# Cross-attention's maxima subtracted by a second one-row product, with wide maxima and its first rows made in the block before

## The chip, the cores and the metric

The kernel runs on one NeuronCore of a Trainium2 chip. Its time is device microseconds of one execution of the whole program; lower is better. It holds three blocks one after another: self-attention (`block_a`), cross-attention (`block_b`) and a mixture-of-experts feed-forward (`block_c`). The residual stream X (4096 tokens by 256, f32) stays in SBUF through all three. The change is in `block_b`, with two small pieces at the end of `block_a`.

## What is computed

```python
x = x + self_attention(layernorm(x))          # block_a
x = x + cross_attention(layernorm(x), ctx)    # block_b, gamma times
x = x + mixture_of_experts(layernorm(x))      # block_c

def cross_attention(q, k, v, gamma):          # x: (64, 64, 256), ctx: (64, 64, 256)
    B, Dq, Lq = q.shape                       # 64 sequences, 64 rows, 256 positions
    h, dq, dv = 8, 8, 8                       # 8 heads of depth 8; v = k = ctx
    qk = einsum('bhdq,bhdl->bhql', qh, kh) / sqrt(dq)
    sm = softmax(qk, axis=-1)
    ret = einsum('bhql,bhdl->bhdq', sm, vh)
    return gamma * ret
```

The 64 tokens of a sequence are the channels (8 heads of 8), and the 256 features are both the queries and the keys. So a sequence has 8 heads, each with a 256 by 256 matrix of scores over a depth of only 8.

## The kernel before

Each of the five engines runs its own instruction list in order, and semaphores alone couple them. No scheduler is involved: the order is the order of the code.

**Steps.** Half a sequence, four heads, is a step `s` (128 steps). A loop body holds 8 steps (`t` = 0 to 7). The four heads of a step lie in the four strips of 32 partitions of `yst` (queries, f16) and `kst` (keys, f16). In a strip the 24 rows are high and low f16 parts, so that one product of 32 rows gives full precision; row 24 of a strip (`MAXROW`) has a second use, below.

**What happens to a step.** Three steps ahead (`AHEAD`), TensorE computes every head's scores with queries on partitions into `B[0]` and `B[1]` in turn (L1039), and VectorE takes the maxima over keys, one reduction of 128x512 for each head (L968). TensorE transposes the 4 columns of maxima for each half of the queries into 4 partitions of `B[2]` (`transpose_max`, L1076), ScalarE copies them negated to `mrow` (L914), and a small transfer issued by ScalarE (L918) puts that row into partition row 24 of each strip of `yst`, which meets a row of constants in `kst`. When the step's turn comes, TensorE computes the scores again with keys on partitions (L1054) into one of three banks, `B[3]` to `B[5]`, chosen by `TURN`: the product itself then holds score minus maximum. ScalarE takes exponentials of 128x512 (L938). TensorE multiplies with the values in f32 (`products`, L1068), four strips of columns side by side, into `B[6]`, and after each half of the products issues six filling products with the identity (`keep_busy`, L1027) whose result nobody reads. Every second step ScalarE copies the numerators (L924) and TensorE transposes them (L1084, four products of 128 columns) into `B[7]`, from which VectorE divides (L974, L979); every fourth step a pair of sequences is transposed back (L1090) and added to X (L985).

**TensorE's order in a step.** For head index k = 0 to 3: two halves, each a maxima product of step s + 3 and a score product of step s (which uses another strip, `ORDER`). After k = 1 come the transposes of maxima, products and filling; after k = 2 the transposes of numerators (odd steps) or outputs (every fourth step), between k = 2 and k = 3; after k = 3 products and filling.

**Queries.** A pair of sequences is one X tile. VectorE takes its statistics (L85, L88), GpSimd the reciprocal deviation (L94, L96), VectorE writes the normalised rows to `y` (L100), SyncE stores them to DRAM (L793) and reads them back three times over in another arrangement (`stack_y`, L801, four transfers), and GpSimd splits them to f16 (L839, L841). At the block's start this is done for pairs 0, 1 and 2 before anything else; all of it waits for `cst_in`, the arrival of `gamma` and `mask`.

**End of block_a.** Its last pass over a group of four tiles has no next group to normalise, so statistics, deviation and normalisation are skipped there (`if not last`).

## Time and profile before

| | us |
|---|---|
| median of 3 runs (1662.73 to 1671.38) | 1668.56 |
| profiled execution | 1652.45 |
| its span, first to last instruction | 1650.5 |
| block_b's first product to last score product | 750.8 to 1237.3 |

The profile is one execution on the slowest (here the only) core. Its page gives busy time by engine, by line and in 40 slices; further views list the instructions of a window in order of time, who waited for whom, and busy time by window. PE is TensorE's products, PEld its loads of weights (they overlap products), DVE VectorE, ACT ScalarE, POOL GpSimd, SPq the issue of transfers by SyncE. A product is shown longer than it occupies the array, because its last columns drain while the next one streams. So for TensorE the distance from one start to the next is the cost, not the duration.

### The profile page before, as it was taken

How to read it: one execution, taken by the hardware profiler on the slowest of the kernel's cores; microseconds unless marked ns; L12 is line 12 of the kernel's file. 1: busy time of each engine (PE TensorE's matmuls, PEld its weight loads, DVE VectorE, ACT ScalarE, POOL GpSimd, SP SyncE). 2: the span in 40 equal slices, each digit the busy share in tenths (PEclk: the TensorE clock that was granted, in tenths of full speed). 3: DMA queues.
4: the chain of work that ended last, by engine and by line, in shares of the span. 5: the costliest groups of instructions: out<-in, count | busy, mean ns of one | idle time of the engine just before them, and what ended most of it. 6: DMA issues, size and time to landing. Idle time of an engine off the chain costs nothing. (4 is left out here: it accounts for less than half of the span.)

```text
span 1650.5 us, 41775 instructions
## 1 busy us (share of the span) xinstructions
PE 1502.6 (91%) x14015; PEld 883.7 (54%) x14015; DVE 1141.1 (69%) x2463; ACT 858.4 (52%) x1733; POOL 839.2 (51%) x950
## 2 busy tenths in 40 slices
PE   6999999999999999966999999999996997999998
PEld 3575757575666657552434444444443554666655
DVE  6757475756656575726888888888877985666643
ACT  4444434352534344433777777777774441555532
POOL 2342524251524334257677777777744675343463
PEclk9999999999999999986999999999998999999999
DMA  8662100000000000002333333333400122443287
GB/s 331 297 298 111 56 15 0 0 0 0 0 0 0 0 0 0 1 31 77 99 105 83 96 105 97 89 102 93 108 23 13 61 82 90 122 118 109 80 151 167
DMA packets 57957, 132.45 MB, mean 80 GB/s; under 512 B 7823, under 2 KB 42511, under 8 KB 57071
## 3 DMA queue, kind: packets, MB, share of 16 engines
q1 hardware_dynamic: 41914, 104.65, 19.7%
q0 software_dynamic: 14928, 26.36, 6.3%
q8 instruction: 53, 0.87, 0.2%
q10 hardware_dynamic: 1024, 0.26, 0.1%
q14 instruction: 38, 0.31, 0.1%
HBM read 104.64 MB, written 62.16 MB: 101 GB/s over the span
## 5 line engine op out<-in xcount | busy, mean ns | idle before, releaser
L968 DVE TENSOR_REDUCE b_mx<-b_bank 128x2 f32<-128x512 f32 x512 | 338.5, 688 | 70.3 <-PE b_bank L1039 66.2
L938 ACT ACTIVATE b_pr<-b_bank 128x512 f32<-128x512 f32 x512 | 294.4, 596 | 111.6 <-PE b_bank L1054 106.6
L232 POOL TENSOR_TENSOR a_pr<-a_pr,a_sm 128x512 f32<-128x512 f32 x64 | 65.4, 1044 | 323.9 <-DVE a_sm L440 323.9
L1039 PE MATMUL b_bank<-b_kst,b_yst 32*128 32x256 f16 x1024 | 170.9, 278 | 57.3 <-POOL b_yst L841 21.4
L416 DVE TENSOR_TENSOR a_qcs<-a_bank,a_tabq 128x512 f32<-128x512 f32 x256 | 162.5, 681 | 86.0 <-PE a_bank L107 85.9
L1054 PE MATMUL b_bank<-b_yst,b_kst 32*128 32x256 f16 x1024 | 170.1, 276 | 0.0
L1068 PE MATMUL b_bank<-b_pr,b_vst 128*32 128x256 f32 x2048 | 165.2, 395 | 0.3 <-ACT b_num L924 0.3
L238 POOL TENSOR_TENSOR a_at<-a_a,a_at 128x512 f16<-128x512 f32 x128 | 146.6, 1167 | 35.4 <-ACT a_at L327 35.4
L105 PE MATMUL a_bank<-a_wh,a_at 128*128 128x256 f16 x512 | 140.1, 274 | 0.0
L106 PE MATMUL a_bank<-a_wl,a_at 128*128 128x256 f16 x512 | 139.6, 273 | 0.0
L107 PE MATMUL a_bank<-a_wh,a_at 128*128 128x256 f16 x512 | 139.6, 273 | 0.0
L1039 PEld LDWEIGHTS b_bank<-b_kst,b_yst 32*128 32x128 f16 x1024 | 53.2, 92 | 150.6 <-issue 61.3
L1341 POOL DMA_INDIRECT y_parts<-c_z,c_destu x71 | 68.3, 962 | 114.9 <-ACT c_z L1483 114.5
L573 PE MATMUL a_bank<-a_qcs,a_kt 128*64 128x256 f32 x1024 | 117.6, 382 | 0.0
L319 ACT ACTIVATE a_a<-a_bank 128x512 f32<-128x512 f32 x128 | 69.5, 597 | 75.2 <-PE a_bank L605 75.2
L1027 PE MATMUL b_bank<-ident 128*32 128x256 f16 x1524 | 101.3, 275 | 0.0
L105 PE MATMUL a_bank<-a_xth,a_wh 128*128 128x512 f16 x256 | 97.5, 381 | 2.4 <-DVE a_kmul L403 1.7
L107 PE MATMUL a_bank<-a_xth,a_wl 128*128 128x512 f16 x256 | 97.0, 379 | 0.0
L106 PE MATMUL a_bank<-a_xtl,a_wh 128*128 128x512 f16 x256 | 97.0, 379 | 0.0
L573 PEld LDWEIGHTS a_bank<-a_qcs,a_kt 128*64 128x64 f32 x1024 | 70.6, 137 | 43.9 <-issue 11.5
L224 POOL TENSOR_TENSOR a_kext<-a_kmul 128x512 f32<-128x512 f32 x32 | 41.5, 1298 | 85.9 <-DVE a_kmul L403 85.9
L1027 PEld LDWEIGHTS b_bank<-ident 128*32 128x32 f16 x1524 | 56.5, 98 | 51.5 <-issue 2.0
(207 smaller groups left out, 3704.2 us busy)
## 6 DMA issues: line engine op xcount, KB each, us to landing
z_slots<-in_pad SPq DMA_DIRECT2D x7, 4356.0 KB
b_c<-in_ctxS SPq DMA_DIRECT2D x32, 512.0 KB, 6.7
b_y<-y_rows SPq DMA_DIRECT2D x128, 96.0 KB
c_z<-z_slots SPq DMA_DIRECT2D x71, 132.0 KB
x_res<-y_parts POOLq DMA_DIRECT2D x16, 512.0 KB, 6.4
b_wst<-in_wC SPq DMA_DIRECT2D x14, 512.0 KB, 7.4
a_at<-in_wA SPq DMA_DIRECT2D x10, 512.0 KB, 7.1
z_slots<-in_pad SPq DMA_DIRECT2D x1, 4488.0 KB
```

Source lines behind the costliest of these rows:

```text
L105: nc.tensor.matmul(out, stat[0], mov[0], start=start, stop=False)
L106: nc.tensor.matmul(out, stat[0], mov[1], start=False, stop=False)
L107: return nc.tensor.matmul(out, stat[1], mov[0], start=False, stop=stop)
L238: nc.gpsimd.tensor_tensor(head_cols(aTl, kv, p), pair_cols(a32[:, p]), head_cols(aTh, kv, p), ALU.subtract).then_inc(a_lo, 1)
L416: ins = nc.vector.tensor_tensor(qCS[:, kv % 2, c, r].rearrange("p (b l) -> p b l", l=L), q, table, ALU.mult)
L573: ins = nc.tensor.matmul(B[2 + u][rows, pp * 256:(pp + 1) * 256], kT[:, p, kv, c, rows], qCS[:, kv % 2, c, :, p * P + 64 * s:p * P + 64 * ...
L938: nc.scalar.activation(pr[:, 4 * (t % 2) + ORDER[k], :], B[3 + TURN[t % 2][k]][:, :], ACT.Exp, scale=1.0 / (S_Y * S_C * float(np.sqrt(XD)) ...
L968: nc.vector.tensor_reduce(out=mx[:, t % 4, k::XJ].unsqueeze(2), in_=B[k % 2][:, :].rearrange("p (t l) -> p t l", t=2), axis=AX.X, op=ALU.m ...
L1027: nc.tensor.matmul(B[2][32 * j:32 * j + 32, c * Q:(c + 1) * Q], fill[:, 32 * j:32 * j + 32], fill[:, :], start=True, stop=True)
L1039: ins = nc.tensor.matmul(B[k % 2][:, q * Q:(q + 1) * Q], yst[rows, r, h, q * P:(q + 1) * P], kst[rows, r, h * Q:(h + 1) * Q], start=True, ...
L1054: ins = nc.tensor.matmul(B[3 + TURN[t % 2][k]][:, l * Q:(l + 1) * Q], kst[rows, r, h * Q + l * P:h * Q + (l + 1) * P], yst[rows, r, h, :], ...
L1068: ins = nc.tensor.matmul(B[6][32 * j:32 * j + 32, h * Q:(h + 1) * Q], vst[:, par, l, v, XJ * h + j, :], pr[:, 4 * (t % 2) + j, l * Q:(l + ...
```

## The change

- The row of maxima is no longer transferred into `yst`. `mrow` becomes 128 partitions wide, and each score product is followed by a second product into the same PSUM columns: `pick` (constants, one row) as weights and the strip's row of `mrow` as the moving operand, of contraction depth 1. ScalarE's 128 small transfers and the waits on them go; scores wait for `m_row` instead.
- To have each head's maxima in partition 0, 32, 64 or 96 after the transpose, `mx` is spread to 128 columns, so the transposes have 128x128 weights.
- The filling products go.
- Maxima are wide: two heads' scores lie in a tensor of two banks (`M[0]`, `M[1]`), and one reduction of 128x1024 takes both. All maxima products of a step are issued at k = 0 and k = 2.
- Scores have two banks, `S[0]` and `S[1]`, instead of three. Transposes of maxima, numerators and outputs share the bank `R`, with new waits between them. Transposes of numerators and outputs move behind k = 3, ahead of the products.
- First rows: the last pass of `block_a` takes statistics of tiles 0 to 3, normalises tiles 0 and 1 and stores them to `y_dram`; `block_b` begins with reading them back and normalises only pair 2 itself.

```diff
@@ block_a
+            for p in range(2):
+                sp.wait_ge(xhat_ok, GT * GROUPS + p + 1)
+                sp.dma_start(y_dram[p].rearrange("r s q -> s r q"), xhat[:, p, :]).then_inc(y_out, 16)
+            sp.wait_ge(y_out, 32)
...
-                if not last:
-                    used = (xhat_ok, GT * i + GT)
-                    ln_rstd(... ln_rs, SETUP, waits=[used])
+                used = (xhat_ok, GT * i + GT)
+                ln_rstd(... ln_rs, SETUP, scale=S_Y if last else 1.0, waits=[used])
                 out_lo(HKV - 2, 1)
...
-                if not last:
-                    ln_statistics(nc, dve, tiles(i + 1), mv, stats, ln_st, ln_mv, i + 1, SETUP)
+                if last:
+                    dve.wait_ge(x_new, GT)
+                ln_statistics(nc, dve, tiles(0 if last else i + 1), mv, stats, ln_st, ln_mv, i + 1, SETUP)
                 pT_lo(HKV - 1)
+                if last:
+                    dve.wait_ge(ln_rs, i + 2)
+                    for j in range(2):
+                        ln_normalise(nc, dve, tiles(0)[j], xhat[:, j, :], mv, rstd, j, xhat_ok)
@@ block_b
-        mx = sb("mx", [P, 4, 8])
-        mrow = sb("mrow", [XJ, 4, Q], F16)
+        mx = sb("mx", [P, 4, 2, P])
+        mrow = sb("mrow", [P, 4, Q], F16)
+        pick = sb("pick", [P, P], F16)
...
-            def insert_max(s, t):
-                act.wait_ge(m_row, s + 1)
-                act.dma_start(yst[MAXROW:P:32, t // 2 % RING, t % 2, :], mrow[:, t % 4, :]).then_inc(m_in[t % 4], 16)
...
-                nc.vector.tensor_reduce(out=mx[:, t % 4, k::XJ].unsqueeze(2), in_=B[k % 2][:, :].rearrange("p (t l) -> p t l", t=2),
+                nc.vector.tensor_reduce(out=mx[:, t % 4, :, 64 * k:64 * k + 64:32].rearrange("p q j -> p j q").unsqueeze(3),
+                                        in_=M[k][:, :, :].rearrange("p (j q) l -> p j q l", j=2), axis=AX.X, op=ALU.max).then_inc(m_red, 1)
...
-                ins = nc.tensor.matmul(B[3 + TURN[t % 2][k]][:, l * Q:(l + 1) * Q], kst[rows, r, h * Q + l * P:h * Q + (l + 1) * P],
-                                       yst[rows, r, h, :], start=True, stop=True)
+                out, row = S[k % 2][:, l * Q:(l + 1) * Q], slice(32 * ORDER[k], 32 * ORDER[k] + 1)
+                nc.tensor.matmul(out, kst[rows, r, h * Q + l * P:h * Q + (l + 1) * P], yst[rows, r, h, :], start=True, stop=False)
+                ins = nc.tensor.matmul(out, pick[row, :], mrow[row, t % 4, :], start=False, stop=True)
...
                     for k in range(XJ):
-                        if more:
-                            maxima_bank(i, t + AHEAD, k)
+                        maxima = more and k % 2 == 0
+                        if maxima:
+                            maxima_bank(i, t + AHEAD, k // 2)
                         scores_bank(s, t, k)
...
                         if k == 1 and max_comes(t, first, last):
                             pe.wait_ge(m_row, s - 1 + AHEAD)
+                            if t % 2 == 0 and not (first and t < 4):
+                                pe.wait_ge(r_ok, 4 * i + (t - 4) // 2 + 1)
+                            if t % 4 == 3 and not (first and t < 7):
+                                pe.wait_ge(x_new, 2 * i + (t - 7) // 4 + 1)
                             transpose_max(s - 1 + AHEAD, (t - 1 + AHEAD) % UN)
-                        if k % 2 == 1 and not (first and t == 0):
-                            products(i if t else i - 1, (t - 1) % UN, k // 2)
-                            keep_busy()
-                        if k == 2 and (divides or outputs):
+                        if k == 3 and (divides or outputs):
+                            pe.wait_ge(m_row, s + AHEAD if max_comes(t, first, last) else SEQS * XS)
...
+                        if k % 2 == 1 and not (first and t == 0):
+                            products(i if t else i - 1, (t - 1) % UN, k // 2)
```

TensorE's rows of the second half of an odd step, k = 2 to the end, in program order. Before (L1039 maxima, L1054 scores, L1084 transposes of numerators, L1068 products, L1027 filling):

```order
1246 L1039 MATMUL b_bank<-b_kst,b_yst 128x256
1247 L1054 MATMUL b_bank<-b_yst,b_kst 128x256
1248 L1039 MATMUL b_bank<-b_kst,b_yst 128x256
1249 L1054 MATMUL b_bank<-b_yst,b_kst 128x256
1250 L1084 MATMUL b_bank<-ident,b_num 128x128 x4
1251 L1039 MATMUL b_bank<-b_kst,b_yst 128x256
1252 L1054 MATMUL b_bank<-b_yst,b_kst 128x256
1253 L1039 MATMUL b_bank<-b_kst,b_yst 128x256
1254 L1054 MATMUL b_bank<-b_yst,b_kst 128x256
1255 L1068 MATMUL b_bank<-b_pr,b_vst 32x256 x4
1256 L1027 MATMUL b_bank<-ident 32x256 x6
```

The same half step after (L1029 maxima, L1044 scores, L1045 the second product, L1074 transposes of numerators, L1058 products):

```order
1212 L1029 MATMUL b_max<-b_kst,b_yst 128x256 x2
1213 L1044 MATMUL b_sc<-b_yst,b_kst 128x256
1214 L1045 MATMUL b_sc<-b_mrow,b_pick 128x256
1215 L1029 MATMUL b_max<-b_kst,b_yst 128x256 x2
1216 L1044 MATMUL b_sc<-b_yst,b_kst 128x256
1217 L1045 MATMUL b_sc<-b_mrow,b_pick 128x256
1218 L1044 MATMUL b_sc<-b_yst,b_kst 128x256
1219 L1045 MATMUL b_sc<-b_mrow,b_pick 128x256
1220 L1044 MATMUL b_sc<-b_yst,b_kst 128x256
1221 L1045 MATMUL b_sc<-b_mrow,b_pick 128x256
1222 L1074 MATMUL b_tr<-ident,b_num 128x128 x4
1223 L1058 MATMUL b_out<-b_pr,b_vst 32x256 x4
```

Four second products came in, six filling ones went, and the transposes moved from between the heads to behind them.

VectorE's rows at the seam of the blocks. Before (from the last rows of `block_a` on):

```order
259 L450 SCALAR_TENSOR_TENSOR a_pt<-a_bank,a_pt 128x512 x2
260 L497 SCALAR_TENSOR_TENSOR x_res<-a_bank,x_res 128x256 x4
261 L112 UNCONDITIONAL_BRANCH
262 L953 UNCONDITIONAL_BRANCH
263 L85 BN_STATS b_stats<-x_res 128x6
264 L88 BN_AGGR b_mv<-b_stats 128x2
265 L100 TENSOR_SCALAR b_y<-x_res,b_mv,b_rstd 128x256
```

After:

```order
259 L85 BN_STATS a_stats<-x_res 128x6 x4
260 L88 BN_AGGR a_mv<-a_stats 128x2 x4
261 L453 SCALAR_TENSOR_TENSOR a_pt<-a_bank,a_pt 128x512 x2
262 L100 TENSOR_SCALAR a_xhat<-x_res,a_mv,a_rstd 128x256 x2
263 L505 SCALAR_TENSOR_TENSOR x_res<-a_bank,x_res 128x256 x4
264 L112 UNCONDITIONAL_BRANCH
265 L947 UNCONDITIONAL_BRANCH
266 L980 MEMSET b_mx 128x1024
267 L981 MEMSET b_pick 128x128
268 L85 BN_STATS b_stats<-x_res 128x6
269 L88 BN_AGGR b_mv<-b_stats 128x2
270 L100 TENSOR_SCALAR b_y<-x_res,b_mv,b_rstd 128x256
```

The statistics and normalisations of tiles 0 and 1 moved ahead of the seam; two memsets came in behind it.

## Rows read from the trace of the kernel before

**Rows 1.** Busy by window: PE, PEld, DVE, ACT, POOL, clock, DMA share, GB/s.
```profile
762.00:1238.00 476.00, 441.63 (x6143) 195.89 (x6146) 402.66 (x807) 363.59 (x715) 341.47 (x421) 0.98 0.32 89
```
**Rows 2.** Tile view, score products: ns min/median/max, first and last start.
```profile
L1054 PE MATMUL b_bank<-b_yst,b_kst x1024: 267/277/417, 762.6 to 1237.3; 32*128 32x256 f16 x171
```
**Rows 3.** Groups by line: reductions, exponentials, the copy of maxima.
```profile
L968 DVE TENSOR_REDUCE b_mx<-b_bank 128x2 f32<-128x512 f32 x512 | 338.5, 688 | 70.3 <-PE b_bank L1039 66.2
L938 ACT ACTIVATE b_pr<-b_bank 128x512 f32<-128x512 f32 x512 | 294.4, 596 | 111.6 <-PE b_bank L1054 106.6
...
L914 ACT ACTIVATE b_mrow<-b_bank 4x256 f16<-4x256 f32 x128 | 45.8, 358 | 38.1 <-PE b_bank L1076 38.1
```
**Rows 4.** TensorE in order of time, an odd step (start, duration, instruction).
```profile
1075.06 0.28 PE L1039 MATMUL b_bank<-b_kst,b_yst 32*128 32x256 f16 x1 [0.91 <-DMA b_yst<-b_mrow]
...
1075.31 0.27 PE L1054 MATMUL b_bank<-b_yst,b_kst 32*128 32x256 f16 x1
1075.51 0.38 PE L1076 MATMUL b_bank<-ident,b_mx 128*4 128x128 f32 x2
1075.82 0.64 PE L1068 MATMUL b_bank<-b_pr,b_vst 128*32 128x256 f32 x8
1076.28 0.39 PE L1027 MATMUL b_bank<-ident 128*32 128x256 f16 x6
1076.61 0.28 PE L1039 MATMUL b_bank<-b_kst,b_yst 32*128 32x256 f16 x1
...
1076.73 0.27 PE L1054 MATMUL b_bank<-b_yst,b_kst 32*128 32x256 f16 x1
1076.93 0.66 PE L1084 MATMUL b_bank<-ident,b_num 128*128 128x128 f32 x4
1077.52 0.28 PE L1039 MATMUL b_bank<-b_kst,b_yst 32*128 32x256 f16 x1
```
**Rows 5.** The same view: transposes of outputs; a second load in one strip.
```profile
1072.60 0.44 PE L1090 MATMUL b_bank<-ident,b_ret 128*128 128x128 f32 x2
...
1072.97 0.28 PE L1039 MATMUL b_bank<-b_kst,b_yst 32*128 32x256 f16 x1
...
1076.62 0.09 PEld L1039 LDWEIGHTS b_bank<-b_kst,b_yst 32*128 32x128 f16 x1
```
**Rows 6.** Who waited for whom, 762 to 1238 (us, times, longest).
```profile
PEld b_bank L1039 <- ACT b_pr L938: 25.2, 77, 1.3
...
PE b_bank L1039 <- DVE b_mx L968: 18.3, 44, 1.0
...
PE b_bank L1039 <- DMA b_yst<-b_mrow: 12.4, 17, 1.6
```
**Rows 7.** Order of time by engine, the seam: PE, DVE, SP, POOL.
```profile
729.41 0.27 PE L107 MATMUL a_bank<-a_wh,a_at 128*128 128x256 f16 x1
750.77 0.61 PE L1039 MATMUL b_bank<-b_kst,b_yst 32*128 32x256 f16 x4 [21.08 <-POOL b_yst L841]
...
733.80 0.18 DVE L88 BATCH_NORM_AGGREGATE b_mv<-b_stats 128x2 f32<-128x6 f32 x1 [2.91 <-DMA b_mask<-in_maskB]
...
740.01 2.94 SPq L801 DMA_DIRECT2D b_y<-y_rows  x4
...
748.78 0.70 POOL L839 TENSOR_SCALAR b_hm<-b_y,b_mask 128x512 f16<-128x512 f32 x1 [4.39 <-issue]
```
**Rows 8.** The end of block_a in order of time: DVE, then POOL.
```profile
714.99 1.29 DVE L450 SCALAR_TENSOR_TENSOR a_pt<-a_bank,a_pt 128x512 f16<-128x512 f32 x2 [3.94 <-ACT a_pt L304]
...
717.02 2.27 POOL L238 TENSOR_TENSOR a_at<-a_a,a_at 128x512 f16<-128x512 f32 x2 [2.40 <-ACT a_at L327]
```
**Rows 9.** Busy by window, columns as rows 1: half clock, mostly half, full.
```profile
744.00:765.00 21.00, 8.51 (x46) 1.87 (x46) 9.82 (x16) 2.42 (x6) 15.20 (x20) 0.50 0.33 92
...
856.00:864.00 8.00, 7.62 (x72) 2.87 (x70) 4.27 (x10) 3.64 (x8) 5.47 (x9) 0.57 0.44 122
864.00:872.00 8.00, 7.84 (x120) 3.38 (x110) 7.46 (x15) 6.53 (x14) 5.09 (x6) 1.00 0.28 71
```

121 lines of the change are left out of this document (55 added, 66 removed).

## The prediction

> **What bounds the kernel now.** I read the busy times of the stage first, then TensorE in order of time, then who waited for whom. The 128 steps take from 762.6 to 1237.3 us, 474.7 us or 3.71 us a step [rows 2]. No engine is full: TensorE 442 of 476 us, VectorE 403, ScalarE 364, GpSimd 341 [rows 1]. The reader is to see that TensorE's order, not one engine's total, makes the step. Its own list, without waits, is read from start to start [rows 4, 5]:
>
> - k = 0 and 1 together, first start to last: 0.25 (75.06 to 75.31). The two products of a pair lie in different strips and start together, so a pair costs one slot of 0.12.
> - last score to transposes of maxima 0.20, transposes to products 0.31, products to filling 0.46, filling to k = 2 0.33.
> - k = 2: 0.12. Then 0.20 to the transposes, 0.59 until k = 3 with numerators (76.93 to 77.52), 0.37 with outputs (72.60 to 72.97); k = 3 0.12, 0.20 to the products, 0.79 through products and filling to the next step.
>
> A step without late transposes is 0.25 + 0.20 + 0.31 + 0.79 + 0.25 + 0.20 + 0.79 = 2.79; an odd one 0.25 + 0.20 + 0.31 + 0.79 + 0.12 + 0.20 + 0.59 + 0.12 + 0.20 + 0.79 = 3.57; one with outputs 3.35. Four steps hold one of the first, two odd, one with outputs: 13.28, or 3.32 a step. So 3.71 - 3.32 = 0.39 us a step, 50 us in all, is waiting: for reductions that free a maxima bank (18.3 us), for exponentials (25.2), for the inserted row (12.4, as the 0.91 us at 1075.06) [rows 4, 6].
>
> **The change, part by part.**
>
> *Filling out.* Now products and filling take 0.46 + 0.33 = 0.79 until the next kind of product starts. Products alone: their columns have streamed after 0.46, when the filling could start; a change of tile shape then costs about 0.10, since filling rows of 0.11 lead to k = 2 after 0.33 = 2 x 0.11 + 0.11 [rows 4]. So 0.56, saving 0.23 twice, 0.46 us a step.
>
> *Second products in.* Eight more a step of 256 columns. Unlike maxima and scores, a score product and its second product use the same strip and the same bank, and the code issues them back to back. Same-strip neighbours in the trace are two maxima halves, 0.12 apart. A floor is 0 (a product in another strip starts 0.01 later), a ceiling 0.12 plus an unhidden load of 0.09 [rows 5]. I take 0.12, the only same-strip row, so k = 0 and 1 become score, second, score, second, in strip 2, then the same in strip 3, whose first starts beside the last of strip 2: 0.36 + 0.01 + 0.36 = 0.73 instead of 0.25. The wide maxima (two strips at once) lie beside these and cost nothing. k = 2 and 3 likewise 0.73.
>
> *Transposes.* Maxima with 128-column weights cost as outputs do: 0.37 to the next kind instead of 0.31. Behind k = 3, late transposes need one change of shape less.
>
> The new list: 0.73 + 0.20 + 0.37 + 0.56 + 0.73 + 0.20 + 0.56 = 3.35 for a step without late transposes, 3.94 odd (+ 0.59), 3.72 with outputs. Four steps 14.95, or 3.74 a step. **TensorE's own work alone now equals what the step takes with all its waits.**
>
> *What else could be late.* Wide maxima: bank `M[0]` is free a whole step before it is needed, so the reductions' waits at k = 0 and 2 go. Two reductions of 1024 cost between 2 x 0.66 x 2 = 2.64 us (no saving) and half of that (only fixed cost); VectorE's 403 us / 128 = 3.15 a step is under 3.74 either way. The inserted row's wait goes. ScalarE has 364 / 128 = 2.84 a step of shown work. Its place in a step: first exponential at 0.36 + 0.28 + 0.06 = 0.70, ends at 1.30, 1.90, the copy of maxima 2.26 [rows 3], then (k = 2 starts at 1.86, full at 2.50) 3.16 and 3.76. TensorE needs the bank of exponential 0 at 1.86, of 1 at 2.23, of 2 at the next step's 0, of 3 at its 0.37. After the shortest step, 3.35, that last is 3.72 against 3.76: a wait of 0.1 once in four steps. The new waits on `R` (the divide's end before an even step's transposes, the sum's end before every fourth): the divide ends near 4.2 (second reduction 3.5, three small operations), the transposes come at 3.94 + 0.93 = 4.87; the sum ends near 4.0, they come at 3.72 + 0.93 = 4.65. Queued behind such a wait would be products and scores, so ScalarE too, but there is slack of 0.6. With the 0.1: 3.76 a step, against 3.71: **+6 us**.
>
> *First rows.* TensorE stands from 729.41 to 750.77. The chain: SyncE reads the rows back at 740.01, GpSimd has them at 748.78, 8.8 us later [rows 7]. What is ahead of 740.01 goes into block_a; the read back then waits only for the mask, here at 733.80. So it starts at 733.9 and TensorE at 744.7: **-6.1 us**. It could be less if the context loads issued just ahead of it slow the read; nothing excludes one or two us. In block_a the statistics (eight small operations, four of them like the 0.18 us one at 733.80 [rows 7]) fall into VectorE's idle 3.94 us before 714.99, and the deviation, two operations on four columns, into GpSimd's 2.40 before 717.02 [rows 8]. TensorE runs on there with earlier work, so both are hidden; without that cover each would cost what it lasts, at most these 3.94 and 2.40 us.
>
> *At half clock.* Block_b starts at half clock (granted 0.50 of the full 2.4 GHz up to 765, after the steps began at 762.6 [rows 2, 9]). With more columns in TensorE's list the first steps, at that clock, cost an estimated 1 us more, and the prologue's three serial rounds about 0.4.
>
> Sum: +6 - 6.1 + 1.4 = **+1.4 us**. Against the profiled execution: 1652.45 becomes 1653.9; the median of the runs, 1668.56, is 1% above that execution, and I carry the difference over: **1670 us**. I call within 0.5% (8.3 us) the same, about what a measurement of this kernel can tell.
>
> **Rivals.**
>
> *B, slower: waits stay.* TensorE's in-order list has waited 0.39 a step until now, and the two score banks are a tighter coupling than three were: a late exponential now stops TensorE two groups later. For it: 25.2 us of such waits already [rows 6]. Against it: the slack worked out above at three of four places. It decides where exponential 3 ends after the next step's 0.37; each 0.1 late in every step is 13 us. I price it at 0.25 a step: +32 us, 1702.
>
> *C, slower: the clock.* At a mean clock of 0.57 TensorE did 72 products in 8 us, in the next 8 us 120 [rows 9]. So half clock runs this stage at 0.6 of its pace. If it held for all of the stage, that is 475 x (120/72 - 1) = +317 us; it decides the sign from some 21 us of half clock (0.4 x 21 = 8.3). Against it: TensorE will wait less than now, not more. I price a fifth of the stage, +63 us, 1732. The Trainium skill (TensorE: Matmul & The Clock Gate, Part 1) says that only busy time keeps the full clock; by it the new list, with hardly a gap, would keep it.
>
> *D, slower: loads in one strip do not hide.* Then each of some 14 same-strip successors costs the load's 0.09 more: 1.26 us a step, +161 us, 1831. The row against it: in one strip the second load starts at 1076.62, 0.01 after the first product, and the product follows 0.12 after the first [rows 4, 5]. The Trainium skill (TensorE: Matmul & The Clock Gate, Part 3, The mechanism) states that loads overlap products in flight only when the row group differs; by that rule this rival would hold, and the row speaks against it, though it shows only one such pair in a row.
>
> *E, faster: my list is too dear.* Slots of 0.107 (256 columns at 2.4 GHz) rather than 0.12 take 12 x 0.013 = 0.16 off a step, and with changes of shape a little cheaper 0.2: 3.56, or -20 us against now, with the start -25: 1645.
>
> *F, much faster: second products are free.* TensorE's list is then 2.8, and ScalarE and VectorE bound at about 3.2: -65 us and the start, 1598. It needs same-strip products to overlap, which no row shows. It is also what would be seen if the change did not do what it says and the products were dropped.
>
> **Chances.** Forecast 0.42 (its own range 1662 to 1678), B 0.20, C 0.05, D 0.06, E 0.22, F 0.05. Faster by over 0.5%: E and F, 0.27. Same 0.42. Slower: B, C, D, 0.31. The range leaves out C, D and F and some of B: 1640 to 1706.
>
> **What would show it.** In the profile after: TensorE's first product of block_b near 744.7, and score groups whose first and last starts lie 0.73 apart, second products 0.12 behind their scores (D: 0.2; F: 0.01). Steps of 3.35, 3.94, 3.72, 3.94 with hardly a wait in front of them (B: waits on the exponentials at k = 1 or 3 in most steps). VectorE waiting for TensorE and not the other way round. The granted clock at 1.0 in nearly all windows of the stage after its start (C: many at 0.5). The forecast is wrong if TensorE's list is bound by something it does not show now, such as the weights' loads, or if the sum of the list is met but the start's 6 us are not.

## The result, and the profile after

| | before | after |
|---|---|---|
| median us, 4 runs each (lowest to highest) | 1668.13 (1662.73 to 1671.38) | 1618.53 (1606.22 to 1640.79) |
| ratio, 95% interval | | 0.969 (0.9641 to 0.9738) |
| profiled execution, its span | 1652.45, 1650.5 | 1606.22, 1604.2 |
| first score product to last | 474.7 | 434.9 (755.8 to 1190.7) |
| us a step | 3.71 | 3.40 |

Faster by 3.1%, 21 us below the low end of the forecast range. The ratio leaves the run of 1640.79 us out as a slow one; e11 below shows that such runs are the kernel's own.

Of the 46.3 us between the two profiled executions, 39.8 are the steps (474.7 to 434.9) and 6.8 are the start of the first score product (762.6 to 755.8). Behind the last score product both kernels need the same 413.

Busy by window, after, columns as [rows 1]: the stage, its undisturbed middle, and three short stretches at its start.

```profile
755.00:1192.00 437.00, 431.99 (x5646) 217.12 (x5650) 373.12 (x557) 354.07 (x715) 341.28 (x422) 0.98 0.35 96
800.00:1150.00 350.00, 346.81 (x4596) 174.79 (x4592) 309.79 (x464) 288.13 (x582) 294.71 (x364) 1.00 0.39 107
757.00:763.00 6.00, 4.99 (x44) 2.50 (x46) 3.63 (x5) 3.44 (x7) 4.88 (x8) 0.50 0.43 127
763.00:769.00 6.00, 6.00 (x58) 1.96 (x51) 3.55 (x3) 3.14 (x7) 4.29 (x5) 0.50 0.00 0
769.00:775.00 6.00, 6.00 (x84) 3.14 (x80) 4.94 (x9) 4.80 (x11) 2.98 (x3) 0.98 0.01 3
```

TensorE has gone from 93% to 99% busy, as the prediction's list wanted, but in a shorter step: the list was costed too dear. (A step is the time from one step's first score product to the next one's.) In order of time, after, two groups of two heads (start, duration, instruction):

```profile
1001.56 0.28 PE L1029 MATMUL b_max<-b_kst,b_yst 32*128 32x256 f16 x2
1001.57 0.30 PE L1044 MATMUL b_sc<-b_yst,b_kst 32*128 32x256 f16 x2
1001.68 0.27 PE L1029 MATMUL b_max<-b_kst,b_yst 32*128 32x256 f16 x2
1001.69 0.29 PE L1045 MATMUL b_sc<-b_mrow,b_pick 1*128 1x256 f16 x2
1001.80 0.29 PE L1044 MATMUL b_sc<-b_yst,b_kst 32*128 32x256 f16 x2
1001.91 0.29 PE L1045 MATMUL b_sc<-b_mrow,b_pick 1*128 1x256 f16 x2
1002.13 0.44 PE L1066 MATMUL b_tr<-ident,b_mx 128*128 128x128 f32 x2
1002.50 0.64 PE L1058 MATMUL b_out<-b_pr,b_vst 128*32 128x256 f32 x8
1003.07 0.28 PE L1029 MATMUL b_max<-b_kst,b_yst 32*128 32x256 f16 x2
1003.08 0.28 PE L1044 MATMUL b_sc<-b_yst,b_kst 32*128 32x256 f16 x1
1003.19 0.27 PE L1029 MATMUL b_max<-b_kst,b_yst 32*128 32x256 f16 x2
1003.20 0.27 PE L1045 MATMUL b_sc<-b_mrow,b_pick 1*128 1x256 f16 x1
1003.31 0.27 PE L1044 MATMUL b_sc<-b_yst,b_kst 32*128 32x256 f16 x1
1003.42 0.27 PE L1045 MATMUL b_sc<-b_mrow,b_pick 1*128 1x256 f16 x1
1003.44 0.28 PE L1044 MATMUL b_sc<-b_yst,b_kst 32*128 32x256 f16 x1
1003.56 0.27 PE L1045 MATMUL b_sc<-b_mrow,b_pick 1*128 1x256 f16 x1
1003.67 0.27 PE L1044 MATMUL b_sc<-b_yst,b_kst 32*128 32x256 f16 x1
1003.78 0.27 PE L1045 MATMUL b_sc<-b_mrow,b_pick 1*128 1x256 f16 x1
1003.98 0.64 PE L1058 MATMUL b_out<-b_pr,b_vst 128*32 128x256 f32 x8
```

The second group is the prediction's 0.73: one head's four products, then the other's (1003.08 to 1003.78 = 0.70). The first is not. At 1001.57 two score products start together. They are one of each head, since each strip's next follows 0.11 or more later, and in the code three products of the first head lie between them; its second product, one of these, starts only at 1001.69. **A later head's product starts beside an earlier head's where its bank is free.** The whole takes 0.34. What "free" means can be read group by group over the stage: where the exponential that frees the second head's bank ended 0.05 us or more before the group's first score, the second head starts 0.02 behind the first (k = 0 of places 0, 4 and 7 of the loop, k = 2 of place 5, medians); where it ended 0.25, 0.30 or 0.38 after it, the second head starts 0.31, 0.36 or 0.43 behind. Over the stage, the medians of first to last start are 0.36 to 0.51 for k = 0 and 1 at six of the eight places of the loop, 0.65 and 0.78 at the other two (mean 0.48), and 0.37 to 0.71 for k = 2 and 3 (mean 0.54).

Who waited for whom, after, 755 to 1192 (us, times, longest):

```profile
PEld b_max L1029 <- ACT b_pr L934: 85.5, 207, 0.6
ACT b_pr L934 <- PE b_sc L1045: 72.3, 135, 1.6
DVE b_mx L961 <- PE b_max L1029: 48.3, 118, 1.8
```

No wait for the maxima row is left, and the longest row of waits for reductions is down from 24.6 us (loads; 18.3 for products [rows 6]) to 6.1. TensorE's loads now wait for the exponential that frees one of two banks. Groups by line, after, answering to [rows 3]:

```profile
L961 DVE TENSOR_REDUCE b_mx<-b_max 128x4 f32<-128x1024 f32 x251 | 305.2, 1224 | 50.0 <-PE b_max L1029 48.3
L934 ACT ACTIVATE b_pr<-b_sc 128x512 f32<-128x512 f32 x512 | 278.2, 597 | 77.5 <-PE b_sc L1045 72.3
```

A reduction of 1024 took 1224 ns, against 2 x 688 for two of 512. And the seam, in order of time by engine (PE, DVE, SP, POOL), answering to [rows 7]:

```profile
730.20 0.27 PE L107 MATMUL a_bank<-a_wh,a_at 128*128 128x256 f16 x1
744.56 0.62 PE L1029 MATMUL b_max<-b_kst,b_yst 32*128 32x256 f16 x8 [14.10 <-POOL b_yst L846]
...
734.50 0.18 DVE L88 BATCH_NORM_AGGREGATE b_mv<-b_stats 128x2 f32<-128x6 f32 x1 [1.66 <-DMA b_mask<-in_maskB]
...
734.54 2.98 SPq L808 DMA_DIRECT2D b_y<-y_rows  x4
...
742.53 0.69 POOL L844 TENSOR_SCALAR b_hm<-b_y,b_mask 128x512 f16<-128x512 f32 x1 [0.97 <-issue]
```

TensorE stands for 14.36 us instead of 21.36, and starts at 744.56; 744.7 was forecast.

### The profile page after: what moved, and what is told of

The parts are those of the page before. It is cut to its first block and busy times, and to the rows that moved or that the text cites. A ratio compares the mean times of both kernels' runs of the same rounds, so it can differ in the third digit from the quotient of the medians.

```text
span 1604.2 us, 39849 instructions
## 1 busy us (share of the span) xinstructions
PE 1490.8 (93%) x13515; PEld 904.6 (56%) x13515; DVE 1110.7 (69%) x2213; ACT 848.2 (53%) x1733; POOL 837.1 (52%) x948
## 5 line engine op out<-in xcount | busy, mean ns | idle before, releaser
L961 DVE TENSOR_REDUCE b_mx<-b_max 128x4 f32<-128x1024 f32 x256 | 311.0, 1224 | 56.3 <-PE b_max L1029 54.6
L934 ACT ACTIVATE b_pr<-b_sc 128x512 f32<-128x512 f32 x512 | 278.2, 597 | 77.5 <-PE b_sc L1045 72.3
L1044 PE MATMUL b_sc<-b_yst,b_kst 32*128 32x256 f16 x1024 | 172.1, 276 | 0.0
L1045 PE MATMUL b_sc<-b_mrow,b_pick 1*128 1x256 f16 x1024 | 170.4, 273 | 0.0
L1058 PE MATMUL b_out<-b_pr,b_vst 128*32 128x256 f32 x2048 | 165.4, 396 | 0.2 <-ACT b_num L921 0.2
L1029 PE MATMUL b_max<-b_kst,b_yst 32*128 32x256 f16 x1024 | 101.0, 279 | 15.4 <-POOL b_yst L846 14.1
L1029 PEld LDWEIGHTS b_max<-b_kst,b_yst 32*128 32x128 f16 x1024 | 28.7, 93 | 121.3 <-ACT b_pr L934 85.5
L292 ACT ACTIVATE a_st<-a_bank 128x512 f32<-128x512 f32 x64 | 38.3, 599 | 84.3 <-PE a_bank L581 84.3
```

The source lines that it names most:

```text
L934: nc.scalar.activation(pr[:, 4 * (t % 2) + ORDER[k], :], S[k % 2][:, :], ACT.Exp, scale=1.0 / (S_Y * S_C * float(np.sqrt(XD)))).then_inc(e ...
L961: nc.vector.tensor_reduce(out=mx[:, t % 4, :, 64 * k:64 * k + 64:32].rearrange("p q j -> p j q").unsqueeze(3), in_=M[k][:, :, :].rearrange ...
L1029: ins = nc.tensor.matmul(M[k][:, 2 * (j % 2) + q, :], yst[rows, r, h, q * P:(q + 1) * P], kst[rows, r, h * Q:(h + 1) * Q], start=True, sto ...
L1044: nc.tensor.matmul(out, kst[rows, r, h * Q + l * P:h * Q + (l + 1) * P], yst[rows, r, h, :], start=True, stop=False)
L1045: ins = nc.tensor.matmul(out, pick[row, :], mrow[row, t % 4, :], start=False, stop=True)
L1058: ins = nc.tensor.matmul(O[32 * j:32 * j + 32, h * Q:(h + 1) * Q], vst[:, par, l, v, XJ * h + j, :], pr[:, 4 * (t % 2) + j, l * Q:(l + 1) ...
```

## The experiments

All runs are compared with the kernel before on the same chip (medians 1664.5 to 1667.7). "Half clock" is the time within the stage (first to last score product of the profiled execution) at a granted 0.50; a step "at full clock" is the mean over steps that lay wholly outside it. Both are of the profiled execution alone, which need not be the median one; the table at the end of this section has its time beside the median.

**Parts undone.** e1, the first rows back in block_b:

```diff
-            for p in range(2):
-                sp.wait_ge(xhat_ok, GT * GROUPS + p + 1)
-                sp.dma_start(y_dram[p].rearrange("r s q -> s r q"), xhat[:, p, :]).then_inc(y_out, 16)
...
+            for p in range(3):
+                statistics(p)
+                normalise(p, p % 2)
```

> The changed kernel with its first rows made inside block_b again, as before the change; all else as changed. Theory: the two parts are independent, and the first rows were worth what the traces show at the seam, TensorE idle for 21.4 us before the change and 14.4 us after it. So 7 us slower than the changed kernel (about 1626 against 1618.5 in the medians), the steps unchanged at 3.40 us each. Rival: part of the faster steps comes from the earlier start (the clock rises earlier); then the 128 steps also take longer than the 435 us of the changed kernel.

Measured 1635.45 (1619.88 to 1644.97), ratio 0.9789 (0.9708 to 0.9869). That is 12 us over the changed kernel on the same chip (e11) and 17 over its first median, where 7 were expected. In the profiled execution (1644.97, the slowest of the four) the stage began at 762.9 instead of 755.8, its steps at full clock took 3.36 as after, and 96 us of it lay at half clock, against 16.8 in the profile of after. The spread that the clock makes is larger than the 7 us, so this run does not price the first rows; e12, later, has them alone.

e2, the kernel before without its filling products:

```diff
-                            keep_busy()
```

> The kernel before with the filling products left out and nothing else changed. Theory: TensorE's own list is 0.46 us a step shorter, but the step then hangs on the narrow reductions, the exponentials and the inserted row, so only a part comes out: 15 to 25 us faster than before (1643 to 1653), steps of about 3.55 us. Rival A, filling was all that was in the way: 3.40 us a step, 40 us faster. Rival B, filling held the clock up: the granted clock falls to half in several windows of the stage, and the kernel is slower than before.

Measured 1670.09, ratio 1.0021 (0.9991 to 1.0051): the same. The stage had 16 stretches of half clock, 122 us in all, where before had 2 and 15.2 us. At full clock a step took 3.64, against 3.69 before, so only 0.05 of the 0.46 us came even there: TensorE's waits grew in its place, for the row from 12.4 to 24.7 us and for reductions from 18.3 to 29.9. The longer half clock took those 6 us (0.05 x 128) back. So the filling was no mere cost of 0.46 us a step. The theory missed; of rival B the half clock came and the slower time did not.

e3, the transfer in place of the second products:

```diff
+                act.dma_start(yst[MAXROW:P:32, t // 2 % RING, t % 2, :], mrow[0:P:32, t % 4, :]).then_inc(m_in[t % 4], 16)
...
-                ins = nc.tensor.matmul(out, pick[row, :], mrow[row, t % 4, :], start=False, stop=True)
```

> The changed kernel with the row of maxima transferred into the queries' tile again by ScalarE's queue, and no second products; wide maxima, two score banks, no filling and early first rows stay. Theory: strips work side by side, so the second products cost 0.23 us in each of two groups where nothing waits, and ScalarE's exponentials two banks back end most groups anyway; leaving them out gains at most 0.1 to 0.2 us a step, and the wait for the inserted row gives back 12 to 20 us: within 10 us of the changed kernel either way. Rival, the second products are a dear part of the list (0.36 us in each group, as I forecast): 40 us faster than the changed kernel.

Measured 1640.22 (1635.15 to 1650.23), ratio 0.9838 (0.9781 to 0.9896), 22 us above after: 23 stretches of half clock (108 us), a step of 3.62 at full clock, and the row waited for again. Neither the theory (within 10 us of after) nor the rival (40 us faster) holds:

```profile
PE b_max L1039 <- DMA b_yst<-b_mrow: 36.2, 28, 2.3
```

**Strips side by side?** e4 keeps all and changes which strips meet, so that scores share theirs with the maxima:

```diff
-        ORDER = (2, 3, 0, 1)
+        ORDER = (0, 1, 2, 3)
```

> The changed kernel with ORDER = (0, 1, 2, 3): the scores of k = 0 and 1 lie in the strips in which the maxima products issued with them lie, instead of in the other two. Theory, a strip is a queue of its own: the maxima halves and the two heads' products take 6 slots in each of two strips, so first to last start of a group is 0.6 us where nothing waits, against 0.37 in the changed kernel; 0.24 us twice a step, some of it under waits for exponentials: 25 to 55 us slower than the changed kernel. Rival, products start strictly in program order and only neighbours overlap: 0.97 us a group against 0.73. Rival, strips do not matter: no change.

Measured 1947.30, ratio 1.17 (1.163 to 1.176). A group took 1.04 us (999.82 to 1000.86), five slots of 0.21 at half clock, as the theory of one queue for each strip has it (0.6 at full clock); the rival's 0.97 at full clock would be about 1.9 here. But the size was nobody's: the whole stage, 772.5 us, ran at half clock, and past its first steps TensorE did not pause in it. Busy by window, e4:

```profile
800.00:1150.00 350.00, 350.00 (x2557) 146.68 (x2555) 177.45 (x262) 163.77 (x323) 163.01 (x203) 0.50 0.21 59
```

**What sets the gain?** e5, narrow reductions from the same four maxima banks:

```diff
-                                        in_=M[k][:, :, :].rearrange("p (j q) l -> p j q l", j=2), axis=AX.X, op=ALU.max).then_inc(m_red, 1)
+                for j in (2 * k, 2 * k + 1):
+                    nc.vector.tensor_reduce(out=mx[:, t % 4, :, 32 * j:32 * j + 1],
+                                            in_=M[k][:, 2 * (j % 2):2 * (j % 2) + 2, :], axis=AX.X, op=ALU.max).then_inc(m_red, 1)
```

> The changed kernel with the width of the reductions alone undone: the same four maxima banks, but four reductions of 128 x 512 a step in place of two of 128 x 1024. From the two profiles the narrow form costs 338.5 us over the stage and the wide one 311.0, so VectorE's work rises from 373 to some 400 us of a stage of 437. Theory (VectorE is not what bounds; TensorE's strips and the exponentials are): 1618 to 1627 us, within 0.5% of the changed kernel. Rival (the wide reduction is where the gain came from, since TensorE's first maxima wait 48 us in all for reductions): the whole 27 us come back, 1640 to 1650.

Measured 1748.19 (1662.80 to 1795.96): both expectations missed. The profiled run, the fastest, had 139 us of half clock; its step at full clock was 3.42, against 3.36 after.

e6, four score banks, two single maxima banks:

```diff
-                    pe.wait_ge(e_exp, g - 1)
+                    pe.wait_ge(e_exp, g - 3)
```

> The changed kernel with four score banks instead of two and, to make room for them, two single maxima banks with narrow reductions (as before). An exponential may then end two groups later before TensorE waits for it. Theory (the two score banks couple TensorE to ScalarE: 85.5 us of weight loads end behind an exponential in the changed kernel): these waits fall below 30 us, but maxima now wait for the narrow reductions as before (about 50 us), so 1600 to 1625 us. Rival (wide maxima carry the gain, the banks are enough): 1635 to 1665, near the kernel before. If the clock falls to half for more than 20 us of the stage, this would add to either.

Measured 1824.08 (1773.48 to 1845.14), both expectations missed, with 604 us of the stage at half clock. Nothing is learnt of the banks from that.

e7 leaves the subtraction of the maxima out of the computation:

```diff
-                ins = nc.tensor.matmul(out, pick[row, :], mrow[row, t % 4, :], start=False, stop=True)
```

> The changed kernel without the second products: the scores go to the exponential without their maxima subtracted (the maxima, their transposes and copies are still worked out, but nothing reads them), so eight products a step are left out. The kernel with the transfer in place of second products ran at 1640, 22 us over the changed kernel. Theory 1 (that loss is the clock: without second products TensorE is idle more and half clock comes back in short stretches): half clock in ten or more places of the stage, a step of 3.4 to 3.8, 1620 to 1645 us. Theory 2 (that loss is the wait for the inserted row, 33 us): no row is waited for here and 0.46 us a step of TensorE's list is gone, so 1575 to 1600 us.

Measured 1588.55 (1588.03 to 1592.11), ratio 0.9543 (0.9517 to 0.957), as theory 2 had it. A step takes 3.27 at full clock, and past the start no half clock comes, with TensorE less busy than in any other kernel of this stage but e3:

```profile
800.00:1150.00 350.00, 303.40 (x3894) 121.13 (x3891) 312.96 (x477) 295.43 (x602) 302.20 (x374) 1.00 0.38 109
```

e8 doubles each second product by one with a row of zeros:

```diff
+                nc.tensor.matmul(out, pick[row, :], none[row, :], start=False, stop=False)
```

> The changed kernel with each second product doubled by one that adds a row of zeros: eight more products a step. If each strip works off its own queue beside the other (theory), a group of two heads with six products per strip takes 0.60 first to last instead of 0.37, at most 0.46 us a step or 59 us in all, less what the waits for exponentials (85 us of weight loads behind them) absorb: 1635 to 1680 us. If groups are serial (the prediction's list), 0.92 us a step or 118 us: 1700 to 1740. If second products cost nothing, within 0.5% of the changed kernel, 1610 to 1627.

Measured 2054.89, ratio 1.2332 (1.2301 to 1.2364), slower than all three expectations, with half clock for all 878.9 us of the stage. Its groups say how far strips run ahead. In order of time, e8, the score products of one group:

```profile
1001.28 0.39 PE L1046 MATMUL b_sc<-b_yst,b_kst 32*128 32x256 f16 x1
...
1001.47 0.42 PE L1047 MATMUL b_sc<-b_none,b_pick 1*128 1x256 f16 x1
1001.68 0.42 PE L1048 MATMUL b_sc<-b_mrow,b_pick 1*128 1x256 f16 x1
1001.69 0.39 PE L1046 MATMUL b_sc<-b_yst,b_kst 32*128 32x256 f16 x1
...
1002.73 0.42 PE L1048 MATMUL b_sc<-b_mrow,b_pick 1*128 1x256 f16 x1
```

The second head's strip joins only at the third slot, 0.41 after the first; the group takes 7 slots from first start to last (1.45) where six a strip side by side would take 5. The bank isn't what holds it: the exponential that frees it ended 0.2 to 1.3 us before each group (medians by place). In the code five products of the first head lie ahead of the second's here, three in the kernel after. When the second head starts (1001.69), one of the five has started and the next starts beside it (1001.68), so it runs ahead of three, as it does after: the running ahead has a reach.

**Is it the idle start?** e9 fills TensorE's wait at the seam and in the prologue; e10 does so with e5's reductions; e11 is after once more; e13 puts second products alone into the kernel before.

```diff
+                for _ in range(n):
+                    nc.tensor.matmul(O[:, 0:Q], fill[:, 0:P], fill[:, :], start=True, stop=True)
...
+            warm(112)
             pe.wait_ge(m_init, 2)
...
+                warm(18)
                 transpose_max(s, s)
```

> The changed kernel with filling products at the start of block_b only: 112 products of 128 x 256 that nothing reads, issued while TensorE stands from 731 to 744.6 us, and 18 ahead of each of the three prologue transposes. Theory (the spread of the changed kernel's runs, 1606 to 1641 us, is how long TensorE stays at half clock after its idle start): the granted clock stays at 1.0 through the start, the stage's first steps run at the full pace, and all runs lie within 10 us of each other, at 1590 to 1606. The half clock of 735.1 to 769.2 in the profile had 13 us of stage in it, so at least 5 us go. Rival (the spread comes from elsewhere, and half clock is set by something in the steps): median within 0.5% of the changed kernel's, the same spread, or slower by up to 5 us where the filling is in the way.

> The kernel with narrow reductions from four maxima banks, with the same filling at the start as the run before. Without filling it took 1663 to 1796 us, with half clock for 105.8 us at the start and again for 51.2 us. Theory (narrow reductions cost 0.12 us a step by themselves, 16 us, and the rest was half clock that TensorE, once in it, took long to leave): with a full clock at the start 1615 to 1650 us. Rival (half clock comes in the middle of the stage whatever the start was): still over 1680.

> The changed kernel once more, unchanged, on the same chip as the others of this group: 1606 to 1641 us as before, with a lower mean clock in each slower run (theory: the time follows the mean clock). If the time does not follow the mean clock, the spread has another cause.

> The kernel before with the second products alone: no transfer of the row, no filling products, and otherwise as before (narrow maxima in two single banks, three score banks, first rows through block_b). Theory 1 (the gain is the transfer's wait and the filling, the rest of the change being small): step 3.4 to 3.5 us and 1620 to 1640. Theory 2 (TensorE has eight more products a step in the same strips, and goes to half clock for long, as in the kernel with narrow reductions): half clock for over 100 us of the stage, 1680 to 1850. I expect theory 2, since the kernels with narrow maxima beside second products both fell into it.

Measured: e9 1646.67 (1606.12 to 1663.36), e10 1665.67 (1630.77 to 1694.27; ratio 0.9862, 0.9817 to 0.9908), e11 1623.90 (1610.41 to 1635.89; 0.9752, 0.9682 to 0.9823), e13 1915.42 (1905.62 to 1929.91; 1.1499, 1.1409 to 1.1589).

Busy by window, e9: the filled wait, the end of the prologue, and what followed.

```profile
731.00:744.00 13.00, 12.19 (x112) 10.67 (x110) 3.38 (x5) 0.00 (x0) 8.28 (x9) 1.00 0.47 144
...
748.00:757.00 9.00, 7.26 (x78) 5.07 (x79) 7.08 (x8) 2.86 (x7) 8.12 (x11) 1.00 0.35 102
758.00:809.00 51.00, 51.00 (x428) 19.66 (x427) 29.09 (x40) 26.30 (x54) 26.23 (x37) 0.50 0.27 71
```

My theory falls: the clock was full all through the filled start and fell once the steps ran, at 757.8 for 51 us and again at 993.3 for 116 us. At half clock TensorE did not pause; before each fall it did. In order of time, e9:

```profile
755.41 0.28 PE L1035 MATMUL b_max<-b_kst,b_yst 32*128 32x256 f16 x2 [0.76 <-ACT b_pr L934]
...
756.81 0.28 PE L1035 MATMUL b_max<-b_kst,b_yst 32*128 32x256 f16 x2 [0.39 <-ACT b_pr L934]
...
992.91 0.44 PE L1072 MATMUL b_tr<-ident,b_mx 128*128 128x128 f32 x2 [0.52 <-DVE b_mx L961]
```

The spread comes from the steps. e10 fell between its theory (1615 to 1650) and its rival (over 1680), and decides nothing. e11 came as expected: over the eight runs of the changed kernel the time follows the mean clock, from 1606.22 us at 0.979 to 1640.79 at 0.949. That clock difference is 0.030 x 2 x 1620 = 97 us more at half clock for 34.6 us more time, 0.36 of each. e13's stage had 638 us of half clock: theory 2, but 65 us beyond its range.

**Rows of the array.** In a second product one row of its strip's 32 holds data. e14 and e15 feed all 32 of after and of e5, with zeros in the other 31 rows of `mrow`: the same values, and the same number of instructions and columns.

```diff
-                out, row = S[k % 2][:, l * Q:(l + 1) * Q], slice(32 * ORDER[k], 32 * ORDER[k] + 1)
+                out, row = S[k % 2][:, l * Q:(l + 1) * Q], slice(32 * ORDER[k], 32 * ORDER[k] + 32)
```

> The changed kernel with second products of 32 rows instead of one: the other 31 rows of mrow are zeros, so the values are the same, and so are the number of instructions and their columns. Theory G (TensorE falls to half clock where its time goes to products that use little of the array, however busy it is): half clock in the stage falls to the start, all runs within 12 us of each other at 1598 to 1612 us, below the changed kernel's median of 1618 to 1624. Rival H (what counts is the number or order of products, not their rows): the same spread and median as the changed kernel, 1606 to 1641. Third: deeper weights cost time by themselves, each load 0.05 us more at worst in 8 products, to 1660.

> The kernel with narrow reductions from four maxima banks (1748 us median, 139 us of half clock in the stage of its fastest run), with second products of 32 rows as in the run before. Theory G: the half clock goes, and what is left is the narrow reductions' own 0.06 us a step, 8 us: 1606 to 1635 us. Rival H: 1663 to 1796 as before.

Measured: e14 **1602.27 (1599.11 to 1604.60)**, ratio 0.9604 (0.958 to 0.9628); e15 1614.63 (1612.04 to 1615.34), 0.9668 (0.9644 to 0.9693). Both lie where theory G put them. e15 against e5's 1748 is the clean test: the order and number of products are the same, and 139 us of half clock become 15. The two ran on different chips, but e17 below, on e5's chip, is as steady. Rival H falls. Between e14 and e15, narrow reductions alone cost 12 us.

e16 writes a product of 128 rows into a maxima bank ahead of the maxima, two a step:

```diff
                     pe.wait_ge(m_red, g - 1)
+                    nc.tensor.matmul(M[k][:, 0, :], fill[:, 0:P], fill[:, :], start=True, stop=True)
```

> The changed kernel with two filling products of 128 x 128 weights by 256 columns a step, each written into a maxima bank just ahead of the maxima. They use the whole array, and cost at most two slots of 0.12 us a step and a change of shape each (0.1), 30 to 55 us, less what lies beside waits. Theory G: no half clock in the stage past the start, a narrow spread, 1610 to 1655 us. Rival H: the list is longer and TensorE fuller, so half clock for over 100 us as in the other kernels with a longer list, 1680 to 1900.

Measured 1929.30, ratio 1.1563 (1.1534 to 1.1593), all of the stage at half clock. Theory G in this simple form falls too: more full-array work did not help, and the time is beyond H's range as well. (These operands are the bits of the identity matrix, nearly all zeros; whether that matters was not tried.)

e17 joins deeper second products and the filled start; e18 puts them into e13.

> Second products of 32 rows together with the filled start (112 products at the seam, 18 ahead of each prologue transpose). Theory (with 32 rows nothing brings TensorE to half clock once it is at full): no half clock from 731 us to the end of the stage, 9.5 us of half clock in the stage gone, worth 3 us: 1594 to 1602. Rival (the stage's first steps fall to half clock whatever came before, as with the filled start and one-row products at 757.8): 1599 to 1640, no better than without filling.

> The kernel before with second products of 32 rows alone (no transfer, no filling, narrow maxima in two single banks, three score banks). With one-row products it took 1915 us, 638 us of its stage at half clock, with 3.73 us a step at full clock. Theory G: most of the half clock goes, and 128 steps of 3.6 to 3.75 are left, 1640 to 1680. Rival (it is the order of this list, not the rows): over 1850.

Measured: e17 **1599.35 (1599.15 to 1599.43)**, ratio 0.9587 (0.9553 to 0.9621), 3.4 us of half clock in the stage, where none was expected; e18 1738.49 (1731.21 to 1743.88), 1.0416 (1.0367 to 1.0466). e18 stands between its theory and its rival: half clock 169 us instead of 638, yet a step of 3.92 at full clock. Beside e15 (3.43, also narrow and deep) that is the worth of what else the change did, the four maxima banks and the order of the list among it: half a microsecond a step. Busy by window, e17:

```profile
731.00:744.00 13.00, 12.09 (x116) 10.62 (x116) 3.20 (x5) 0.00 (x0) 8.38 (x10) 1.00 0.45 146
755.00:763.00 8.00, 7.61 (x88) 3.60 (x88) 5.64 (x8) 5.21 (x11) 7.25 (x10) 0.79 0.37 111
800.00:1150.00 350.00, 345.81 (x4630) 174.96 (x4629) 310.53 (x467) 289.65 (x586) 294.63 (x365) 1.00 0.38 107
```

The two filled starts tell what the rows do. e9 and e17 fall to half clock at the same place, 757.8 and 757.7, behind the same two pauses of TensorE (0.76 and 0.39 us: the first two rows of e9 above, and the same in e17). With one row e9 stayed at half clock for 51.2 us, with 32 rows e17 was back after 3.4. So here the deeper products did not keep the clock from falling, they shortened the stay. e5 and e15 agree: two falls in mid-stage each, of 51.2 and 3.4 us in e5, of 3.4 and 3.4 in e15; and so do e13 and e18, with stays of up to 464 and up to 34 us. One-row products do not always stay long: after's own fall at 1141.3 lasted 3.4.

e12, the kernel before with the first rows alone (e1's edit the other way round):

> The kernel before with the first rows alone: their normalisation and the way to memory moved into block_a, all else as before. By the gap at the seam, 14.4 us in the changed kernel against 21.4, 7 us less: 1657 to 1663 against 1667. Rival (the first maxima and steps wait for something else than the rows when these come early): under 3 us.

Measured 1662.44 (1648.91 to 1666.21), ratio 0.9953 (0.9919 to 0.9987), 0.5% or 8 us; just inside the theory's range (1657 to 1663), though the medians alone differ by 4.9; its profile shows TensorE's first maxima at 745.12, for 750.77.

All runs, by the time that TensorE spent at half clock in the stage:

| kernel | median us | profiled us | half clock | PE busy, 800 to 1150 | step, full clock | step, half clock |
|---|---|---|---|---|---|---|
| e17 deep, start filled | 1599 | 1599 | 3 | 346 of 350 | 3.36 | |
| e14 deep | 1602 | 1599 | 10 | 348 | 3.35 | 4.3 |
| e7 no second products | 1589 | 1588 | 12 | 303 | 3.27 | 3.7 |
| before | 1668 | 1652 | 15 | 323 | 3.69 | |
| e15 narrow, deep | 1615 | 1615 | 15 | 336 | 3.43 | |
| after | 1619 | 1606 | 17 | 347 | 3.36 | 4.5 |
| e11 after again | 1624 | 1610 | 30 | 348 | 3.36 | 4.8 |
| e12 first rows alone | 1662 | 1662 | 30 | 318 | 3.74 | 4.3 |
| e1 no first rows | 1635 | 1645 | 96 | 347 | 3.36 | 5.2 |
| e3 transfer | 1640 | 1650 | 108 | 299 | 3.62 | 4.4 |
| e2 before, no filling | 1670 | 1680 | 122 | 306 | 3.64 | 4.8 |
| e5 narrow | 1748 | 1663 | 139 | 341 | 3.42 | 5.2 |
| e10 narrow, start filled | 1666 | 1675 | 165 | 342 | 3.40 | 5.3 |
| e9 start filled | 1647 | 1663 | 167 | 347 | 3.36 | 5.3 |
| e18 second alone, deep | 1738 | 1739 | 169 | 340 | 3.92 | 6.1 |
| e6 four score banks | 1824 | 1838 | 604 | 348 | 3.55 | 5.4 |
| e13 second alone | 1915 | 1908 | 638 | 349 | 3.73 | 6.1 |
| e16 filler | 1929 | 1926 | 753, all | 350 | | 5.9 |
| e4 same strips | 1947 | 1946 | 773, all | 350 | | 6.1 |
| e8 doubled | 2055 | 2056 | 879, all | 350 | | 6.9 |

(The half-clock steps of e14, e7, after and e12 are means of two or three steps, mostly the stage's first, which are not like the rest: the same list took 5.3 over 28 steps in e9. The others are means of 5 to 127.) The last three never left half clock, and busy share does not tell these kernels apart: 100% busy is where it is worst, 87% where it is free of it. How far the lower clock stretches the step goes with it only in part: the three that never came back have 5.9 to 6.9, but e13 and e18 share 6.1 with 638 and 169 us at half clock.

The gain of the steps, 3.69 to 3.36 at full clock, is of no part alone. Without the second products, with the transfer in their place, the changed kernel takes 3.62 (e3); second products alone, in the kernel before, take 3.73 (e13) or 3.92 (e18).

## Why the prediction was wrong

**The step that failed: "so k = 0 and 1 become score, second, score, second, in strip 2, then the same in strip 3", 0.73 a group.** It took the list as one queue, although the rows it came from showed two heads starting together. In the kernel before, k = 0 and 1 are four pairs of a maxima and a score product, three slots or 0.36 if each pair costs one; the 0.25 of [rows 4] is two, since the first head's second score and the second head's first start together:

```profile
1075.18 0.27 PE L1054 MATMUL b_bank<-b_yst,b_kst 32*128 32x256 f16 x1
...
1075.19 0.28 PE L1054 MATMUL b_bank<-b_yst,b_kst 32*128 32x256 f16 x1
```

Measured are 0.48 and 0.54 (above). With these the prediction's own sum gives 3.74 - 0.25 - 0.19 = 3.30 a step, and the step at full clock was 3.36, against 3.76 forecast. The list's other terms held: 0.22, 0.37, 0.57 and 0.20 in the rows from 1001.91 to 1003.98, for 0.20, 0.37, 0.56 and 0.20. The steps took 434.9 us where 128 x 3.76 = 481 were forecast, and these 46 us are nearly all of the 48 between the profiled execution and its forecast (1606.2 for 1653.9). The groups that do take some 0.7 are those where the second head's bank waits for an exponential, so the two engines' coupling and the list's cost are one thing: they can't be added up as I did. The Trainium skill (TensorE: Matmul & The Clock Gate, Part 3, The mechanism) calls products strictly first in, first out, monotone in start and end. Read so, 0.73 would stand; the row of two starts at 1001.57 ahead of 1001.69 speaks against it.

**Second products: forecast +0.96 a step (two groups of 0.73 for 0.25), measured 0.11.** That is e14 against e7, 13.7 us over 128 steps, both with little half clock. Same-strip successors came at 0.11 to 0.12 as forecast (1003.31 to 1003.42), so D fell. F (1598) was 20 us too fast and E (1645) 27 too slow, and if F came nearer that is luck, for its mechanism is not what happened: the products don't overlap in one strip. They lie in the other strip's slots and in what TensorE would otherwise stand idle, 47 us of the 350 in e7 and 2 in e14.

**Filling: "saving 0.23 twice, 0.46 us a step".** As a saving wrong: taken out alone it gave 0.05 a step at full clock, since waits took its place, and nothing in all, since half clock took that back (e2). What it gave together with the rest of the change no run isolates.

**C, the clock.** Priced about right (0.4 of each microsecond at half clock, measured 0.36) and argued with the wrong sign: "TensorE will wait less than now, not more" is no protection. The changed kernel stays by a narrow margin on the good side; one step back in the reductions' width (e5) costs 130 us. The Trainium skill (the same page, Part 1), that busy time keeps the full clock, does not hold here as far as the trace's busy share tells: e4, e8 and e16 were busy for all 350 us and had half of it. What the traces do bear out is that pauses come before the falls (e9 above; e2, e3). The clock is also why a single profile misled at first: the 1606 us execution is the best of eight.

**B, waits.** For the exponential they rose from 25.2 to 85.5 us, as B had it, but these are loads that wait while earlier products are still under way (TensorE was 99% busy); the step did not grow by them. **E** gave the right sign for the wrong reason: slots are still 0.11 to 0.12, and changes of shape cost what was forecast.

**First rows.** Right: TensorE starts 6.2 us earlier for 6.1 forecast (the pause itself is 7.0 shorter here, and 5.4 between e1 and e11), and alone they are worth 8 us with an interval of 2 to 14 (e12). Nothing in block_a grew: its last product starts at 729.0 to 730.6 in the runs with them and at 729.0 to 731.5 in those without. **Reductions.** Right: two of 1024 take 2.45 us, between the 2.64 and 1.32 of the prediction (which took 0.66 for one of 512, where [rows 3] have 0.688), and VectorE is not the bound, though the width is worth 12 us (e15 to e14).

Open: what the chip goes by when it lowers the clock. That rows fed to the array matter is shown (e5 to e15, e13 to e18), and that in e9 and e17 they shorten the stay and not the fall; why, and why the dense filler did not help, is not. e3 and e2 fall to half clock at 299 and 306 us busy and e7 at 303 does not. The traces show a difference: past the stage's first steps TensorE's longest pause between two products is 0.80 us in e7, while e3 and e2 have pauses of up to 2.3 and 2.1. That is not a rule: e15 fell behind pauses of 0.74 and 0.77, and no run changes the pauses alone.

## What to carry over

Cost TensorE's list per strip, not as one queue: products in other strips start beside one another as far as their banks are free, and only a few products ahead (three here). Read the granted clock of several executions before believing a step time, and if products of few rows fill TensorE, try feeding the strip's unused rows with zeros, which cost no measurable time here (a step of 3.35 for 3.36): it made this kernel 16 us faster and its runs agree within 6 us instead of 35, within 0.3 with the start filled.

## What was new of the hardware

- TensorE at half clock for 753 to 879 us of stage on end while it was busy, from 770 on without a pause (e4, e8, e16). Pauses come ahead of a fall (e9: 0.76 and 0.39 us before 757.8), but once at half clock being busy did not bring the full clock back.
- Second products of 32 rows are as fast as those of one row (means 270 and 273 ns), and change how the clock is granted: behind the same fall 3.4 us at half clock (e17) instead of 51.2 (e9).
- Score products of a later head start beside earlier ones out of the code's order, over three of its products but not over five (e8).
